# Embedding gathers, feature products and three dense layers on 8 cores: another order of tile 0's work on TensorE, and a last quarter in three steps

**Profile.** How to read it: one execution, slowest core, us unless ns; L and a number is a source line. 1 busy time by engine, 2 the same in 40 slices (tenths; PEclk the granted TensorE clock), 3 DMA queues, 4 the chain that set the end, 5 groups by cost and what they waited for, 6 DMA issues and landing times.

```text
span 74.2 us, 1241 instructions; the slowest of 8 cores (71.8 to 74.2 us)
## 1 busy us (share of the span) xinstructions
PE 65.7 (88%) x460; PEld 60.7 (82%) x460; DVE 44.1 (59%) x71; ACT 43.6 (59%) x87; POOL 47.6 (64%) x70
## 2 busy tenths in 40 slices
PE   4999999999999999999999980099999999769980
PEld 4889887889998998999799970099999997659750
DVE  2499996999999999860026639200532356851311
ACT  2559954998799797655635664034559048442220
POOL 3286869888888888888887888878888500010000
PEclk9999999999999999999999999555799999999999
DMA  0969999999999961111111111112111110000000
GB/s 7 234 194 331 287 287 307 296 320 277 369 381 336 320 180 52 35 44 35 35 44 35 53 53 35 40 35 55 51 44 35 35 35 0 0 0 0 0 0 1
DMA packets 2988, 9.06 MB, mean 122 GB/s; under 512 B 1019, under 2 KB 1030, under 8 KB 2854
## 3 DMA queue, kind: packets, MB, share of 16 engines
q1 hardware_dynamic: 1874, 6.74, 27.6%
q0 software_dynamic: 1088, 2.23, 12.5%
q10 hardware_dynamic: 20, 0.01, 0.1%
HBM read 8.98 MB, written 0.00 MB: 121 GB/s over the span
## 4 chain that ended last, share of the span: by engine, by line
POOL 48%; PE 28%; issue 10%; DMA 6%; DVE 3%; ACT 1%; DVEq 0%
POOL gath L367 39%; PE p_gram L440 11%; POOL cleared L358 9%; PE p_gram L450 4%; DMA gath<-in_gather_table,idx 4%; DMA ids_and_bases<-in_ids_and_bases 3%; PE p_ring L416 3%; PE p_ring L455 2%; PE p_b L450 2%; PE p_a L450 2%; DVE gram L573 2%; PE p_a L447 1%; PE p_b L455 1%; PE p_b L462 1%; DVE raw_then_late L756 1%
## 5 line engine op out<-in xcount | busy, mean ns | idle before, releaser
L367 POOL DMA_INDIRECT gath<-in_gather_table,idx x34 | 37.4, 1101 | 11.0 <-POOL cleared L358 7.6
L440 PE MATMUL p_gram<-et 128*128 128x108 f32 x128 | 17.4, 295 | 0.1
L440 PEld LDWEIGHTS p_gram<-et 128*128 128x128 f32 x128 | 16.6, 210 | 0.6 <-DVE et L562 0.3
L573 DVE COPY gram<-p_gram 32x216 f32<-32x216 f32 (+2 forms) x20 | 9.2, 458 | 11.8 <-PE p_gram L440 11.5
L573 ACT COPY gram<-p_gram 32x216 f32<-32x216 f32 (+2 forms) x20 | 8.9, 446 | 6.4 <-PE p_gram L440 6.2
L562 ACT COPY et<-p_ring 128x512 f32<-128x512 f32 (+2 forms) x11 | 6.5, 612 | 8.4 <-PE p_ring L416 7.1
L744 DVE TENSOR_TENSOR table_lo<-raw_then_late,table_hi 128x1024 fp32r<-128x1024 f32 (+1 forms) x8 | 9.9, 1254 | 1.6 <-ACT table_hi L600 1.6
L600 ACT CAST table_hi<-raw_then_late 128x1024 fp32r<-128x1024 f32 (+1 forms) x8 | 8.5, 1074 | 3.1 <-DMA raw_then_late<-in_onehot_table 1.8
L734 DVE TENSOR_TENSOR onehot<-p_a,rowno 128x1024 fp32r<-128x1024 f32 (+1 forms) x10 | 9.4, 995 | 0.0
L358 POOL MEMSET cleared<- 128x256 f32 x28 | 9.1, 326 | 0.0
L416 PE MATMUL p_ring<-ident,gath 128*128 128x128 f32 x30 | 5.4, 298 | 4.1 <-DMA gath<-in_gather_table,idx 4.0
(11 more groups left out here) (68 smaller groups left out, 73.2 us busy)
## 6 DMA issues: line engine op xcount, KB each, us to landing
raw_then_late<-in_onehot_table SPq DMA_DIRECT2D x9, 512.0 KB, 9.4
w<-in_w SPq DMA_DIRECT2D x1, 1280.0 KB, 11.1
raw_then_late<-in_onehot_table SPq DMA_DIRECT2D x1, 640.0 KB, 6.1
gath<-in_gather_table,idx POOLq DMA_INDIRECT x34, 2.8
ids_and_bases<-in_ids_and_bases SPq DMA_DIRECT2D x1, 34.0 KB, 1.9
small<-in_small SPq DMA_DIRECT2D x1, 20.0 KB, 7.3
ids_rows<-in_ids_onehot ACTq DMA_DIRECT2D x1, 10.0 KB
out_y<-y_sb SPq DMA_DIRECT2D x1, 1.0 KB
```

What stands on the lines that cost most here:

```text
L367: pool.indirect_dma_start(gath[:, g, :], None, a["gather_table"], bass.IndirectOffsetOnAxis(ap=idx[:, g:g + 1], axis=0)).then_inc(landed, 16)
L440: last = nc.tensor.matmul(gram_columns(b, q), stat, mov, start=True, stop=True)
L573: last = copy(dst.rearrange("p (h q) m -> p h q m", h=banks), src)
```

**Timings so far.**

- time, median of 3 runs: 76.68 us (76.03 to 77.3)
- the profiled execution: time / span of its slowest core: 76.31 us / 74.2 us
- spans of the 8 cores: 73.0, 72.9, 74.2, 73.4, 73.9, 72.7, 71.8, 73.6 us
- mean granted TensorE clock of them: 0.977, 0.953, 0.954, 0.977, 0.954, 1.000, 1.000, 0.953
- busy: PE, DVE, ACT, POOL: 65.7 (88%), 44.1 (59%), 43.6 (59%), 47.6 (64%) us
- chain that ended last, by engine: POOL 48%, PE 28%, issue 10%, DMA 6%, DVE 3%, ACT 1%
- granted clock in 40 slices of the span (tenths): 9999999999999999999999999555799999999999

**Task.**

```python
def reference(dense_ctx, ids, tbl_0, ..., tbl_26, W_top1, b_top1, W_top2, b_top2, W_top3):
    e = jnp.stack([tbl_0[ids[:, 0]], ..., tbl_26[ids[:, 26]]], axis=1)   # (2048, 27, 128) float32
    dot = jnp.einsum('bnd,bmd->bnm', e, e)
    iu, ju = jnp.triu_indices(27, k=1)
    z = dot[:, iu, ju]                                                   # 351 products per sample
    h = jnp.concatenate([z, dense_ctx], axis=1)                          # dense_ctx (2048, 16)
    h = jnp.maximum(h @ W_top1 + b_top1, 0.0)                            # (367, 512)
    h = jnp.maximum(h @ W_top2 + b_top2, 0.0)                            # (512, 256)
    return h @ W_top3                                                    # (256, 1)
```

**Modification.**

`STEP_UNITS` makes three steps of 2, 1 and 1 gathers of the last quarter, with gram batches of 4, 2 and 2 matmuls for them, the last of which goes to the second bank of its buffer. In TensorE's list gram batch 4 and tile 0's turn stand ahead of tile 1's quarter 1, layer 1 of tile 0 ahead of gram batch 5, half of its layer 2 ahead of gram batch 6 and half after step 0, its layer 3 ahead of tile 1's turn. The lists of ScalarE and VectorE follow. `ids_f` and `pick` have 128 rows instead of 10, those from 10 on being zero in `ids_f`.

```diff
-STEP_UNITS = [(0, 3), (3, 1)]
+STEP_UNITS = [(0, 2), (2, 1), (3, 1)]
...
-        ids_f = sb("ids_f", [NO, PER_CORE], fp32r)
+        ids_f = sb("ids_f", [128, PER_CORE], fp32r)
...
-        pick = sb("pick", [NO, NO], fp32r)
+        pick = sb("pick", [128, NO], fp32r)
...
-        GRAM = [...][:-1] + [(TILES - 1, 24, 3), (TILES - 1, 27, 3), (TILES - 1, 30, 2)]
+        GRAM = [...][:-1] + [(TILES - 1, 24, 4), (TILES - 1, 28, 2), (TILES - 1, 30, 2)]
+        GRAM_AT = [0] * (len(GRAM) - 1) + [512]
...
-        l2_sums = [[p_b[:, 0:TILE], p_ring[0][:, 0:TILE]], [p[:, 0:TILE] for p in p_ring]]
-        l3_sums = [p[0:1, 3 * TILE:4 * TILE] for p in (p_a, p_b)]
+        l2_sums = [[p_b[:, 0:TILE], p_a[:, 0:TILE]], [p[:, 0:TILE] for p in p_ring]]
+        l3_sums = [p_b[0:1, 3 * TILE:4 * TILE] for _ in range(TILES)]
...
-                        last = nc.tensor.matmul(ids_of(u, engine)[:, i, :], pick[:, t:t + 1].to_broadcast([NO, 128]), ids_f[:, :], start=True, stop=True)
+                        last = nc.tensor.matmul(ids_of(u, engine)[:, i, :], pick[:, t:t + 1].to_broadcast([128, 128]), ids_f[:, :], start=True, stop=True)
...
@@ the list of TensorE
             gram_batch(3)
-            quarter(1, 1)
             wait_moved(pe, ("quarter", 1, 0))
             gram_batch(4)
             for b in range(NB):
                 turn_pairs(0, b)
-            wait_moved(pe, ("quarter", 1, 1))
-            gram_batch(5)
-            quarter(1, 2)
+            quarter(1, 1)
             pe.wait_ge(w12_loaded, 16)
             pe.wait_ge(zt_ready["act"], 1)
             for m in range(M1):
                 for b in range(NB):
                     layer1_block(0, b, m)
-            wait_moved(pe, ("quarter", 1, 2))
-            gram_batch(6)
-            step(0)
+            wait_moved(pe, ("quarter", 1, 1))
+            gram_batch(5)
+            quarter(1, 2)
             for m in range(M1):
                 wait_h1(pe, 0, m)
             for c in range(M1):
                 layer2_block(0, c, 0)
+            wait_moved(pe, ("quarter", 1, 2))
+            gram_batch(6)
+            step(0)
+            for c in range(M1):
+                layer2_block(0, c, 1)
+            step(1)
             wait_moved(pe, ("step", 0))
             gram_batch(STEP_BATCH)
-            step(1)
+            step(2)
+            wait_moved(pe, ("step", 1))
             gram_batch(STEP_BATCH + 1)
-            wait_moved(pe, ("step", 1))
+            wait_moved(pe, ("step", 2))
             gram_batch(STEP_BATCH + 2)
-            for c in range(M1):
-                layer2_block(0, c, 1)
+            layer3(0)
             turn_pairs(1, 0)
...
                 if m == 0:
+                    pe.wait_ge(y_ready, 1)
                     turn_pairs(1, 1)
...
-            layer3(0)
             for c in range(M1):
                 wait_h1(pe, 1, c)
...
@@ the list of ScalarE
             gram_out(3)
-            move("quarter", 1, 1)
...
+            move_turned(0, 0, NB)
             gram_out(4)
-            move_turned(0, 0, NB)
+            move("quarter", 1, 1)
+            layer1_relus(0)
             gram_out(5)
             move("quarter", 1, 2)
-            layer1_relus(0)
+            layer2_relus(0)
+            gram_out(6)
             move("step", 0)
-            gram_out(6)
-            layer2_relus(0)
+            move("step", 1)
             for b in range(STEP_BATCH, len(GRAM)):
                 gram_out(b)
+            act.wait_ge(l3_filled, 1)
+            nc.scalar.copy(y_sb[0:1, 0:TILE], l3_sums[0]).then_inc(y_ready, 1)
...
-            act.wait_ge(l3_filled, 1)
-            nc.scalar.copy(y_sb[0:1, 0:TILE], l3_sums[0]).then_inc(y_ready, 1)
...
@@ the list of VectorE
+            dve.wait_ge(zeros_made, 1)
+            nc.vector.tensor_copy(ids_f[:, :], zeros[:, 0:1].to_broadcast([128, PER_CORE])).then_inc(ids_f_cleared, 1)
...
-            nc.vector.tensor_copy(ids_f[:, :], ids_rows[:, :]).then_inc(ids_f_made, 1)
+            dve.wait_ge(ids_f_cleared, 1)
+            nc.vector.tensor_copy(ids_f[0:NO, :], ids_rows[:, :]).then_inc(ids_f_made, 1)
...
             gram_out(4)
+            layer1_relus(0)
             gram_out(5)
-            layer1_relus(0)
             gram_out(6)
+            layer2_relus(0)
             gram_out(STEP_BATCH)
-            move("step", 1)
+            move("step", 2)
             for b in range(STEP_BATCH + 1, len(GRAM)):
                 gram_out(b)
             turn_samples(1)
             move_turned(1, 1)
-            layer2_relus(0)
             layer1_relus(1)
```

More of the change, by code:

```diff
@@ L186, in build @@
         pads_zeroed = sem("pads_zeroed")
+        ids_f_cleared = sem("ids_f_cleared")
         ids_f_made = sem("ids_f_made")
@@ L221, in build @@
         BY_DVE = [("step", STEPS - 1)]
-        GRAM = [(k, 8 * q, 8) for k in range(TILES) for q in range(QUARTERS)][:-1] + [(TILES - 1, 24, 3), (TILES - 1, 27, 3), (TILES - 1, 30, 2)]
+        GRAM = [(k, 8 * q, 8) for k in range(TILES) for q in range(QUARTERS)][:-1] + [(TILES - 1, 24, 4), (TILES - 1, 28, 2), (TILES - 1, 30, 2)]
         STEP_BATCH = TILES * QUARTERS - 1
+        GRAM_AT = [0] * (len(GRAM) - 1) + [512]
         EARLY = RING.index(("oh", NU - 1)) + 1
@@ L247, in gram_columns @@
             per_bank = n if n <= 4 else n // 2
-            at = q // per_bank * 512 + q % per_bank * 4 * FEATS
+            at = GRAM_AT[b] + q // per_bank * 512 + q % per_bank * 4 * FEATS
             return p_gram[b % 2][:, at:at + 4 * FEATS]
@@ L570, in move_gram @@
                 banks, per_bank = (1, n) if n <= 4 else (2, n // 2)
-                src = p_gram[b % 2][rows, :].rearrange("p (h c) -> p h c", h=2)[:, 0:banks, 0:per_bank * 4 * FEATS]
+                first = GRAM_AT[b] // 512
+                src = p_gram[b % 2][rows, :].rearrange("p (h c) -> p h c", h=2)[:, first:first + banks, 0:per_bank * 4 * FEATS]
                 src = src.rearrange("p h (q c m) -> p h q c m", c=4, m=FEATS)[:, :, :, j, :]
@@ L780, in _ @@
             nc.vector.memset(zeros[:, :], 0.0).then_inc(zeros_made, 1)
+            dve.wait_ge(zeros_made, 1)
+            nc.vector.tensor_copy(ids_f[:, :], zeros[:, 0:1].to_broadcast([128, PER_CORE])).then_inc(ids_f_cleared, 1)
             dve.wait_ge(iota_made, 1)
-            nc.vector.tensor_scalar(pick[:, :], off_diagonal[0:NO, 0:NO], 0.0, None, ALU.is_equal)
+            nc.vector.tensor_scalar(pick[:, :], off_diagonal[:, 0:NO], 0.0, None, ALU.is_equal)
             nc.vector.tensor_scalar(ident[:, :], off_diagonal[:, :], 0.0, None, ALU.is_equal).then_inc(ident_made, 1)
```

**Effect.** Slower: a run takes 2.4% more time than it did.

| | before | changed |
|---|---|---|
| time, median of 6 runs each | 76.36 us (75.53 to 77.3) | 78.47 us (77.36 to 80.37) |
| ratio, 95% interval | | 1.0244 (1.0153 to 1.0335) |
| profiled execution: time / slowest span | 76.31 / 74.2 us | 77.36 / 75.3 us |
| fastest span among its cores | 71.8 us | 70.5 us |

The kernel became slower, by 2.4% (the interval reaches from 1.5% to 3.4%). Medians in this text are over all runs of a kernel; a ratio leaves out the runs in which a whole die was disturbed, and stands only where enough runs are left.

What follows compares the result with a forecast made beforehand. TensorE's queue was taken to bound the slowest core from 48.2 to 62 us, then the last gather's landing. Sum: 76.7 - 1.9 (sample transposes) - 0.4 (layer 3) = 74.4 us; predicted 74.5 us, range 73.4 to 76.3.

Steps and rivals of the forecast that it cites:

- TensorE is bound from 48.2 us: On the slowest core, moving gram batch 4 and tile 0's turn into TensorE's wait takes 2.3 us off its queue.
- the last gather's landing sets the end: After the queue shortens, TensorE waits for each of the last gathers; the landing at about 60.6 us sets the end.
- Sample transposes 1.9 us earlier: Tile 1's sample transposes start near 62.3 us instead of 64.22, gaining 1.9 us.
- Layer 3 earlier gives 0.4 us: Tile 0's layer 3, 0.53 us between tile 1's first and second layers, moves into an idle stretch; gains some 0.4 us.
- The 128-row spread costs nothing: Clearing ids_f and spreading the ids with 128 rows cost nothing on the gather chain.
- The strongest other way: Clock falls between 53 and 63 us, slowing gram batches and layers; gives back 2.5 us or more, 77 us; slower 0.07.

**Why the prediction was wrong.**

**The main cause.** On each chip used here one core has a TensorE that works below its recorded pace from about 41 to 54 us, and the new order of 44 to 56 us makes that core the slowest. With early gram batch 4, turn and layer 1 put alone into the kernel before, the kernel took 78.27 us against 76.03: seven cores had 72.3 us (median; the full clock in 25 of 28 spans), the highest of them 72.8, while one had 76.2, up from 73.65. In the changed kernel such a core was the slowest in all six runs, 76.7 us against 72.9 for the others.

**It is not the whole miss.** The highest of the other seven cores had 74.7 us (median of the six runs), and the slowest core of the kernel before 74.2 to 74.7 (profiled execution, and medians of the runs beside the experiments). So without the slow core the changed kernel would have been about level with the kernel before, and not 2.2 us faster. What took the forecast gain from the ordinary cores was the clock, which fell in the last layers on five of eight cores at 1.4 us each, and a queue of TensorE that was still there on four of these seven.

**That core was there before**, and could have been found. This is core 5 of the kernel before, in the profiled execution that the prediction read (timeline):

```profile
42.32 1.93 PE L440 MATMUL p_gram<-et 128*128 128x108 f32 x16
...
46.01 1.07 DVE L573 COPY gram<-p_gram 32x216 f32<-32x216 f32 x2 [2.77 <-remote]
...
46.24 0.66 PE L416 MATMUL p_ring<-ident,gath 128*128 128x128 f32 x4 [2.00 <-DMA gath<-in_gather_table,idx]
...
46.74 1.93 PE L440 MATMUL p_gram<-et 128*128 128x108 f32 x16
...
49.04 1.96 PE L440 MATMUL p_gram<-et 128*128 128x108 f32 x16
...
49.95 1.07 DVE L573 COPY gram<-p_gram 32x216 f32<-32x216 f32 x2 [1.26 <-PE p_gram L440]
...
52.49 0.66 PE L416 MATMUL p_ring<-ident,gath 128*128 128x128 f32 x4 [1.49 <-DMA gath<-in_gather_table,idx]
...
53.79 1.08 DVE L573 COPY gram<-p_gram 32x216 f32<-32x216 f32 x2 [2.77 <-remote]
```

The record has batch 3 from 42.32 to 44.25, then a wait. But VectorE, idle, could start its copy only at 46.01, and those of the next batches at 49.95 and 53.79, 1.3 and 2.8 us after the recorded ends. The copies are 3.9 and 3.8 us apart, where the record has 1.9 us of products for each and, between batches 3 and 4, four transposes of 0.66 us together. The granted clock is 1.000 throughout. The wait ahead of quarter 1 that the trace shows is for the most part no free time on this core: TensorE was still behind. Its lateness fell into the two waits for gathers and cost little (span 72.7 us); with work put into the wait it is passed on to all that follows.

**Step by step.**

- *TensorE is bound from 48.2 us, and 2.3 us come off its queue by moving batch 4 and turn into the wait; then the last gather's landing sets the end.* This step failed. It was read from core 2 and taken for all eight. It held on three cores, 1, 3 and 4 of the changed kernel, where TensorE waits for the last gather and the sample transposes start 4.9 to 5.0 us after that gather does; the kernel before needed 6.3 on core 2 and 5.75 on core 6, whose clock did not fall. On four others TensorE still transposed the last gather out of its queue, without a wait, and the way was 5.7 to 6.4 us. On the slow core it was 8.35: quarter 2 was transposed at 56.7 us, against 52.5 on core 1, and the last gather itself was held 1.43 us at its gate, which waits for batch 5.
- *Sample transposes 1.9 us earlier.* Too much: they start at 62.0 us in the median of the eight cores, before at 63.2, which is 1.2 us; on core 2, for which the forecast was made, at 63.55 where it was 64.22; on the slow core, the one that counts, at 65.85.
- *Layer 3 earlier gives 0.4 us.* It gave a little more: with a full clock the way from the sample transposes to the last copy went from 8.17 to 7.56 us.
- *The 128-row spread costs nothing.* Right as far as can be measured: alone it made 76.1 us against 76.47, ratio 1.0101 (0.9936 to 1.0267).
- *The strongest other way: the clock falls between 53 and 63 us and takes 2.5 us or more of the gain, 77 us.* Half right. It fell at 62 to 69 us on five of eight cores and cost each 1.4 us (9.0 against 7.56 us). The new tail alone (three steps, layers 2 and 3 early, the 128 rows; layer 1 late) took 78.54 us against 76.03, and the clock fell on 38 of 42 spans of its ordinary cores, against 26 of 42 before; on three of the eight cores of its trace it fell in the last layers, where it fell on none before. But with matmuls of zeros in TensorE's late waits no clock fell between 56 and 73 us, and the slow core still took 79.2 us where the others took 73.9.

**What stays open.** Why that core's TensorE is slow, and why the core ends almost 4 us behind the others (76.7 against 72.9 us) rather than level when work is moved into the wait. In part its recorded clock falls too, just while layer 1 runs: with the early order and ScalarE's copies of the quarters put first, the 24 matmuls of layer 1 took 4.4 us on the slow core (from 52.17 to 56.54) and 2.7 on an ordinary core of the changed kernel. A longer wait for ScalarE's copy is at most a small part: with that wait cut from 1.33 to 0.71 us the kernel took 78.51 us against 76.59 for the kernel before, with the longer wait 78.27 against 76.03 on another chip. Not followed up either is why the new tail alone puts the sample transposes 6.9 us behind the start of the last gather on a core at full clock, where the kernel before needs 5.75. Also open is how the two costs share the 2.1 us; each part alone already costs 2.2 to 2.5, and since the slowest core alone counts, they don't add up.

**What to carry to other kernels.**

Where the metric is the slowest core, read the place of a change on every core, and ask of each wait to be filled whether it is there on the worst one. Compare the recorded end of a batch with the start of the idle engine that copies it out: a lag of 2 us there, where the ordinary cores here had less than 0.1, meant a TensorE that was behind its own record. And after a filling, look where the pauses went, since the clock that no longer falls in the middle can fall in the last layers, where nothing hides it.

**What the runs showed of the hardware.**

- A TensorE can run at about half pace while its granted clock is recorded as 1.000: 3.1 to 3.9 us between the copies of successive batches on one core of a chip, in every kernel here, where a batch takes 1.8 to 1.9 us in the record. On core 2 of the kernel before a batch took 3.38 us while the recorded clock was at 1.2 GHz, so the slow core's pace is near that of the lower clock. The Trainium skill, "TensorE: Matmul & The Clock Gate", section "Seeing it yourself", warns that the recorded clock events have been seen to be unreliable and should be cross-checked. The lag between recorded ends and the copy engines' starts, 1.3 to 3.2 us, fits that warning; whether it is the recorded clock that is wrong, or something else that slows this core, no run here shows.
- TensorE's pace early on differed with the number of rows in the products that spread the ids. With ids spread by 10-row products, the first one-hot table's 16 matmuls took 3.7 to 5.3 us on the eight cores; with 128-row products of the same columns 3.6 to 3.9, and the 12 matmuls of zeros after the spread 1.5 to 2.8 instead of 2.9. The recorded clock is 1.00 in both. It brought nothing that could be measured: with the 128 rows alone the kernel took 76.1 us against 76.47, and the clock fell on 34 of 35 spans of the ordinary cores, against 30 of 49 before on that chip.
- Filling the wait for tile 1's quarter 1 (4.0 us on core 2 before) with real work kept the clock up in one kernel and not in two others. With batch 4, turn and layer 1 early and nothing else changed, 25 of 28 spans of ordinary cores had the full clock throughout, against 16 of 42 before on the same chip. With batch 4 and the turn alone early it fell in 41 of 42, and in the changed kernel, with the new tail beside the early order, in 33 of 42.
